# Layer norm of x in transposed form, from a second layout of x

## What was changed

The host hands in a second copy of x, `x_t`, with features on the partitions. From batch 4 on, GpSimd writes only the two rows of each tile's mean and reciprocal deviation into MEANVAR (now 32 columns wide); VectorE turns them in 32x32 squares (LNT); SyncE stores them in DRAM (`ln_rows`), waits for that store, and spreads them over all 128 partitions (LNB); GpSimd subtracts and multiplies in transposed form (XN), and ScalarE reads XN from SBUF for HT. TensorE's transposes of x and the wait of HT for them remain only for batches 0 to 3. The statistics of a batch are taken one period earlier (batch 5's before the first period), and the rows are turned one period ahead of their use. SyncE's loop over periods is unrolled.

```diff
-DVE_AT = dict(turn=0, statistics=5, y=2)
+DVE_AT = dict(turn=0, statistics=5, y=2, rows=2)
...
+            def load_turned(b):
+                wait(sp, xhat_ready, b.count(1, 1 - RING))
+                sp.dma_start(XT[b.slot][:, :, :], x_t[b.known]).then_inc(xt_loaded[b.slot], 16)
+            def store_rows(b):
+                sp.wait_ge(rows_turned, b.known - FIRST_X + 1)
+                sp.dma_start(ln_rows[b.pair].rearrange("j (g p) -> g j p", p=SQUARE), LNT[:, :]).then_inc(rows_stored, 16)
+            def spread_rows(b):
+                sp.wait_ge(rows_stored, 16 * (b.known - FIRST_X + 1))
+                sp.dma_start(LNB[:, b.pair, :, :, :].rearrange("p t n q -> p (t n q)"),
+                             ln_rows[b.pair, 0:2 * TILES].rearrange("j p -> (j p)").unsqueeze(0).to_broadcast(
+                                 [EMB, 2 * TILES * LANES])).then_inc(rows_loaded[b.pair], 16)
...
                     swap(prep)
+                if later.exists():                       # later = b + 5
+                    store_rows(later)
+                    load_turned(later)
+                    spread_rows(later)
...
                     max_rows(following)
...
-            def normalise(b):                            # GpSimd, b + 4
-                wait(pool, stats_ready, b.count(1, 1))
-                wait(pool, xhat_ready, b.count(1, 0))
...
-                pool.tensor_tensor(CENTRED[:, :, :], xs, mv[:, :, 0].unsqueeze(2).to_broadcast([LANES, TILES, EMB]),
-                                   ALU.subtract).then_inc(ln_step, 1)
...
-                wait(pool, xT_ready, b.count(1, 0))
-                pool.tensor_tensor(XH[:, :, :], CENTRED[:, :, :], SCALER[:, :].unsqueeze(2).to_broadcast([LANES, TILES, EMB]),
-                                   ALU.mult).then_inc(xhat_ready, 1)
+            def normalising_rows(b):                     # GpSimd, b + 5
+                wait(pool, stats_ready, b.count(1, 1))
+                mv = MEANVAR[:, b.pair, 0:TILES, 1]
+                pool.tensor_tensor(VAR[:, b.pair, :], mv, CONST[:, 1, 0:TILES], ALU.add).then_inc(ln_step, 1)
+                wait(pool, ln_step, b.count(1, 1 - FIRST_X))
+                pool.tensor_tensor(mv, VAR[:, b.pair, :], CONST[:, 0, 0:TILES], ALU.pow).then_inc(rows_ready, 1)
+            def normalise_turned(b):                     # GpSimd, b + 4
+                wait(pool, rows_loaded[b.pair], b.in_pair(16) - 16 * FIRST_X // 2)
+                wait(pool, xt_loaded[b.slot], b.in_slot(16) - 16)
+                pool.tensor_tensor(CENT[:, :, :], XT[b.slot][:, :, :], LNB[:, b.pair, :, 0, :], ALU.subtract).then_inc(centred, 1)
+                wait(pool, centred, b.count(1, 1 - FIRST_X))
+                wait(pool, hT_ready, b.count(1, 0))
+                pool.tensor_tensor(XN[:, :, :], CENT[:, :, :], LNB[:, b.pair, :, 1, :], ALU.mult).then_inc(xhat_ready, 1)
...
             def modulate(b):
-                wait(act, xT_ready, b.count(1, 1))
+                if b.known is not None and b.known < FIRST_X:
+                    wait(act, xT_ready, b.count(1, 1))
+                    normed = P[:, 0:SEQ]
+                else:
+                    wait(act, xhat_ready, b.count(1, 1))
+                    wait(act, v_ready, b.count(1, 0))
+                    normed = XN[:, :, :].rearrange("p t q -> p (t q)")
...
+            def turn_rows(b):                            # VectorE, b + 5, step 2
+                wait(dve, rows_ready, b.count(1, 1 - FIRST_X))
+                wait(dve, rows_stored, b.count(16, -16 * FIRST_X))
+                dve.transpose(LNT[:, :], MEANVAR[:, b.pair, :, :].rearrange("p t n -> p (t n)")).then_inc(rows_turned, 1)
...
-                tail, prep, ahead = b.plus(-1), b.plus(3), b.plus(5)
+                tail, prep, later, ahead = b.plus(-1), b.plus(3), b.plus(5), b.plus(6)
...
+            dve.wait_ge(meanvar_set, 1)
+            turn_rows(Batch(0, FIRST_X))
+            measure(Batch(0, FIRST_X + 1))
             iteration(Batch(0, 0))
...
-                    if ahead.exists() and s == PE_AT["turn_x"]:
-                        turn_x(ahead)
```

More of the change, by code:

```diff
@@ L34 @@
 FIRST_X = 4
-PE_AT = dict(qk=0, values=(3, 5, 7), last_values=1, turn_y=2, turn_y_back=3, v=4, turn_max=5, out=6, turn_x=7, gates=3)
+SQUARE = 32
+PE_AT = dict(qk=0, values=(3, 5, 7), last_values=1, turn_y=2, turn_y_back=3, v=4, turn_max=5, out=6, gates=3)
 ACT_AT = dict(copy_ot=1, copy_yt=3, copy_v=4, copy_mt=5, copy_o=6, modulate=7)
-DVE_AT = dict(turn=0, statistics=5, y=2)
+DVE_AT = dict(turn=0, statistics=5, y=2, rows=2)
 LAST = BATCHES - 1
@@ L74, in in_slot, with in_pair @@
         return self.turn * each + (self.k // RING + 1) * each
+    def in_pair(self, each):
+        return self.turn * (RING // 2 * each) + (self.k // 2 + 1) * each
     def early(self):
@@ L83, in wait, with adaln_block @@
         engine.wait_ge(sem, value)
-def adaln_block(nc: bass.Bass, x, wq, wk, wv, wo, rope, eye, pick, c_t, wmod, k0, k1, k2, scales, gate_rows, out):
+def adaln_block(nc: bass.Bass, x, wq, wk, wv, wo, rope, eye, pick, c_t, wmod, k0, k1, k2, scales, x_t, gate_rows, ln_rows, out):
     f32, f32r, bf16, u8 = mybir.dt.float32, mybir.dt.float32r, mybir.dt.bfloat16, mybir.dt.uint8
@@ L122, in adaln_block @@
         BN = sb("BN", [LANES, TILES, 6])
-        MEANVAR = sb("MEANVAR", [LANES, 2, TILES, 2])
+        MEANVAR = sb("MEANVAR", [LANES, 2, SQUARE // 2, 2])
         CONST = sb("CONST", [LANES, 3, GROUP])
@@ L127, in adaln_block @@
         ONE = sb("ONE", [LANES, 2])
-        SCALER = sb("SCALER", [LANES, TILES])
-        CENTRED = sb("CENTRED", [LANES, TILES, EMB])
         XH = sb("XH", [LANES, TILES, EMB])
+        XT = [sb(f"XT{r}", [EMB, TILES, LANES]) for r in range(RING)]
+        LNT = sb("LNT", [LANES, SQUARE])
+        LNB = sb("LNB", [EMB, 2, TILES, 2, LANES])
+        CENT = sb("CENT", [EMB, TILES, LANES])
+        XN = sb("XN", [EMB, TILES, LANES])
         HT = sb("HT", [EMB, SEQ])
@@ L200, in adaln_block @@
         swapped = sem("swapped")
+        xt_loaded = [sem(f"xt_loaded{r}") for r in range(RING)]
+        rows_loaded = [sem(f"rows_loaded{n}") for n in range(2)]
+        meanvar_set, rows_ready, rows_turned, rows_stored, centred = (
+            sem("meanvar_set"), sem("rows_ready"), sem("rows_turned"), sem("rows_stored"), sem("centred"))
         q_ready, k_ready, v_ready, v_copied = sem("q_ready"), sem("k_ready"), sem("v_ready"), sem("v_copied")
@@ L331, in iteration @@
             def iteration(b):
-                prep, following = b.plus(3), b.plus(1)
+                prep, following, later = b.plus(3), b.plus(1), b.plus(5)
                 if prep.exists():
-                    if b.known is None or prep.known >= RING:
+                    if prep.known >= RING:
                         clear_max_rows(prep)
                     swap(prep)
+                if later.exists():
+                    store_rows(later)
+                    load_turned(later)
+                    spread_rows(later)
                 if b.known == 0:
@@ L345, in _ @@
                 whole_stack(Batch(0, n))
+            load_turned(Batch(0, FIRST_X))
             max_rows(Batch(0, 0))
+            store_rows(Batch(0, FIRST_X))
+            spread_rows(Batch(0, FIRST_X))
             sp.wait_ge(norow_set, 1)
[L348 to L352, removed]
+            for b in range(BATCHES):
                 iteration(Batch(0, b))
@@ L377, in deviation @@
                 wait(pool, xhat_ready, b.known - 1)
-                pool.tensor_tensor(VAR[:, b.pair, :], MEANVAR[:, b.pair, :, 1], CONST[:, 1, 0:TILES], ALU.add).then_inc(var_ready, 1)
+                pool.tensor_tensor(VAR[:, b.pair, :], MEANVAR[:, b.pair, 0:TILES, 1], CONST[:, 1, 0:TILES], ALU.add).then_inc(var_ready, 1)
                 pool.wait_ge(var_ready, b.known + 1)
                 pool.tensor_tensor(RSTD[:, b.pair, :], VAR[:, b.pair, :], CONST[:, 0, 0:TILES], ALU.pow).then_inc(rstd_ready, 1)
-            def normalise(b):
+            def normalising_rows(b):
@@ L384, in normalise @@
                 wait(pool, stats_ready, b.count(1, 1))
-                wait(pool, xhat_ready, b.count(1, 0))
-                mv = MEANVAR[:, b.pair]
-                pool.tensor_tensor(VAR[:, b.pair, :], mv[:, :, 1], CONST[:, 1, 0:TILES], ALU.add).then_inc(ln_step, 1)
-                xs = X[:, b.known, :, :] if b.known is not None else X[:, bass.ds(b.number(), 1), :, :].rearrange("p o t e -> p (o t) e")
-                pool.tensor_tensor(CENTRED[:, :, :], xs, mv[:, :, 0].unsqueeze(2).to_broadcast([LANES, TILES, EMB]),
-                                   ALU.subtract).then_inc(ln_step, 1)
@@ L391, in normalise @@
-                wait(pool, ln_step, b.count(3, 1 - 3 * FIRST_X))
-                pool.tensor_tensor(SCALER[:, :], VAR[:, b.pair, :], CONST[:, 0, 0:TILES], ALU.pow).then_inc(ln_step, 1)
-                wait(pool, ln_step, b.count(3, 3 - 3 * FIRST_X))
-                wait(pool, xT_ready, b.count(1, 0))
```

(26 more changed lines are left out.)

## The program it belongs to

```python
mod = (_silu(L0_c) @ L0_wmod).reshape(16, 6, 1, -1)   # sa, ca, ga, sb, cb, gb
h = _layernorm(x, axis=-1) * (1 + ca) + sa             # (x - m) / sqrt(v + 1e-5)
x = x + ga * attention(h, w_q, w_k, w_v, w_o)          # 16 heads of 8, rotary q and k
h = _layernorm(x, axis=-1) * (1 + cb) + sb
x = x + gb * ffn(h)                                    # three layers of +1/-1 weights, 128-512-512-128
```

## The kernel as it stood

| | us |
|---|---|
| median of three runs (353.24 to 355.39) | 354.24 |
| the profiled execution's own time | 353.63 |
| its span | 351.8 |
| busy over the span: PE 319.1, DVE 269.3, ACT 224.7, POOL 195.4 | |
| busy in 103.05 to 170.00 (66.95 us, five periods): PE 64.42, DVE 59.58, ACT 53.50, POOL 51.55 | |
| landing of a DMA, median: SWAPPED<-TURNED 2.0, ST<-MROW 2.1, ST<-QKP 2.5 | |

### Its profile

The page is one execution under the profiler, slowest core; times in us unless marked ns, Lnnn a source line. Parts: engine busy times, 40 slices in busy tenths (PEclk is TensorE's granted clock), DMA queues, the critical chain, the costliest instruction groups (busy, mean ns, idle before and its releaser), DMA issues.

```text
span 351.8 us, 8631 instructions
## 1 busy us (share of the span) xinstructions
PE 319.1 (91%) x2873; PEld 191.1 (54%) x2873; DVE 269.3 (77%) x442; ACT 224.7 (64%) x450; POOL 195.4 (56%) x312
## 2 busy tenths in 40 slices
PE   2763799999999999999999999999989999999995
PEld 2640344445554444544554544445567878888883
DVE  3869798898898898899899899876356676677452
ACT  3250378787787787787787787876634645454442
POOL 4667656956966966969999968812112133023100
PEclk9986699999999999999999999999999999999998
DMA  6964054425325325225224244000000000000000
GB/s 193 298 137 104 10 173 114 105 47 122 89 62 125 79 58 131 70 64 133 69 70 122 50 101 101 9 9 3 0 0 32 7 22 30 30 0 30 30 32 30
DMA packets 39676, 25.43 MB, mean 72 GB/s; under 512 B 4048, under 2 KB 39264, under 8 KB 39520
## 3 DMA queue, kind: packets, MB, share of 16 engines
q1 hardware_dynamic: 39200, 24.80, 27.2%
q10 hardware_dynamic: 448, 0.27, 0.4%
HBM read 5.12 MB, written 2.11 MB: 21 GB/s over the span
## 4 chain that ended last, share of the span: by engine, by line
PE 68%; POOL 8%; DVE 7%; issue 6%; ACT 6%; DMA 3%; ACTq 0%; SPq 0%; DVEq 0%; POOLq 0%
PE OT L1152 14%; PE S L1118 11%; PE S L1271 8%; PE S L1272 8%; PE P L1080 4%; DVE NMAX L838 4%; PE S L1106 3%; PE P L1185 2%; PE P L1169 2%; ACT OTS L630 2%; PE P L1281 2%; PE S L1261 2%; PE P L1282 2%; PE P L1093 2%; ACT HT L598 2%
## 5 line engine op out<-in xcount | busy, mean ns | idle before, releaser
L838 DVE TENSOR_REDUCE NMAX<-S 128x4 f32<-128x1024 f32 x128 | 154.4, 1221 | 22.4 <-PE S L1106 20.6
L625 ACT ACTIVATE PT<-S 128x512 f32<-128x512 f32 x256 | 139.1, 600 | 20.9 <-PE S L1118 19.4
L1106 PE MATMUL S<-ST 64*128 64x256 bf16 x512 | 83.7, 282 | 7.2 <-DVE NMAX L838 6.9
L1118 PE MATMUL S<-ST 64*128 64x256 bf16 x512 | 84.5, 275 | 4.3 <-ACT PT L625 2.0
L1152 PE MATMUL OT<-PT,VS 128*32 128x256 f32 x1024 | 68.5, 385 | 0.2 <-ACT PT L625 0.2
L929 DVE SCALAR_TENSOR_TENSOR LO<-S,HI 128x512 fp32r<-128x512 f32 x64 | 41.9, 688 | 31.3 <-ACT HI L688 30.4
L1118 PEld LDWEIGHTS S<-ST 64*128 64x128 bf16 x512 | 33.0, 94 | 45.9 <-ACT PT L625 30.5
L1271 PE MATMUL S<-HI,W 128*128 128x512 f32 x128 | 51.8, 404 | 0.4 <-DVE LO L929 0.4
L688 ACT ACTIVATE HI<-S 128x512 fp32r<-128x512 f32 x56 | 30.8, 604 | 33.0 <-PE S L1272 31.0
L1272 PE MATMUL S<-LO,W 128*128 128x512 f32 x128 | 50.5, 395 | 0.0
L1152 PEld LDWEIGHTS OT<-PT,VS 128*32 128x32 f32 x1024 | 26.7, 109 | 24.9 <-issue 13.1
(11 more groups left out here) (129 smaller groups left out, 473.6 us busy)
## 6 DMA issues: line engine op xcount, KB each, us to landing
ST<-QKP SPq DMA_DIRECT2D x94, 128.0 KB, 2.5
SWAPPED<-TURNED SPq DMA_DIRECT2D x52, 64.0 KB, 2.0
out<-OUT SPq DMA_DIRECT2D x8, 256.0 KB, 2.1
X<-in_x SPq DMA_DIRECT2D x1, 1024.0 KB, 9.3
ST<-MROW SPq DMA_DIRECT2D x16, 64.0 KB, 2.1
GA<-gate_rows SPq DMA_DIRECT2D x1, 1024.0 KB, 4.5
ST<-NOROW SPq DMA_DIRECT2D x12, 64.0 KB, 2.1
ROPE<-in_rope SPq DMA_DIRECT2D x1, 512.0 KB, 4.0
```

The lines of the kernel that those rows point to most:

```text
L625: act.activation(PT[:, h % (2 * QUAD), :, :], S2[h % 2][:, :, :], ACT.Exp).then_inc(exp_ready, 1)
L838: dve.tensor_reduce(NMAX[:, b.pair, :, :, j].rearrange("p t a -> p a t"), S1[j % 2][:, :, :, :], AX.X, ALU.max, negate=True).then_inc(max_ ...
L1106: ins = pe.matmul(S1[j % 2][:, a, t, :], rows[:, 0, t * LANES:(t + 1) * LANES], rows[:, 1, :], start=True, stop=True)
L1118: ins = pe.matmul(S2[h % 2][:, t, :], rows[:, 1, t * LANES:(t + 1) * LANES], rows[:, 0, :], start=True, stop=True)
```

## On the chip

The kernel needs nearly the same time, 0.42% more.

The changed kernel is 0.4% slower: 356.28 us median of 20 runs (354.11 to 357.64) against 354.54 us of the kernel before in 20 runs on the same chips, a ratio of 1.0042 with a 95% interval of 1.0025 to 1.0059. Forecast were 348.0 us.

The account below looks back on a forecast made before the run. TensorE was taken to hold the chain over the twelve periods, 64.42 us busy in 66.95 us. The sum was 354.24 - 6.7 (about 0.56 us a period) + 0.5 (prologue) = 348.0 us, range 345.0 to 352.0.

Parts of the forecast that it names:

- The gain per period: On TensorE's chain, 0.38 us of transposes and 0.2 us waiting go: about 0.56 us a period, 6.7 us over twelve.
- The prologue: Before iteration 0 VectorE also measures batch 5 and turns rows; at most about 0.5 us comes onto the path.
- The store, the spread and the load of x run a batch ahead: In each period these transfers precede their use by a batch; the sum has no term for them.
- The prediction's own way to slower: SyncE's queue stops for rows' store; shifted scores start 1 us late in twelve periods, about 359 us; slower: 0.08.
- of the same price: On GpSimd, four operations are swapped for four of the same sizes, with no cost in the sum.

## Afterwards

### Why the prediction was wrong

**The main cause.** The change loses once, in the first of its periods, more than the steady periods win. It put the store of the layer norm's rows, a wait for its landing, a 128 KB load and a 256 KB spread on SyncE's queue ahead of the one 1 MB load of the gate rows, and the next batch's maximum rows come after that load. The gate load then took 8.2 us instead of 4.5 us, the maximum rows landed 5.7 us after their issue instead of 2.1 us, and TensorE idled 3.43 us for them; y was first turned 6.90 us later than before. With the gate load put ahead of the rows' store and the spread behind the maximum rows, in that one period and with every transfer kept, the kernel went from 1.0042 times the time before to 0.9897 times (0.9858 to 0.9935), by the medians of all runs from 356.28 to 352.28 us, and was faster than the kernel before. Which of the two moves gave back how much was not taken apart.

This fits the Trainium skill, "DMA: Bandwidth & Descriptors", section "Queues, rings and completion order", which says that a transfer's semaphore increment lands only after every earlier write from the same DMA engine. The trace agrees: the maximum rows, issued 2.7 us after the gate load, landed at 56.9 us, right after its 56.7 us. In the kernel before they were issued as far behind it and landed at 51.9 us, after its 51.6 us; so it is the gate load, 1.45 us later in its start and 3.7 us longer, that made them late.

**The gain per period: right.** The prediction took 0.38 us of transposes and about 0.2 us of waiting for HT off TensorE's chain, 0.56 us a period. The steady period fell by 0.68 us, from 13.46 to 12.78 us; ScalarE's write of HT no longer waited and the projection found it ready. Its wait for HT had been 2.1 us in eleven periods, 0.19 us each, so the 0.2 us was right as well; where the rest of the 0.68 us comes from is not shown. In the nine periods after the first turning of y this gave 5.53 us; 9 x 0.56 would be 5.04 us.

**The prologue: charged too much.** At most 0.5 us was charged for the statistics and the turn moved there. They took 0.44, 0.25 and 0.20 us of VectorE, as estimated, and nothing of it came onto the path: the first shifted scores came 0.50 us earlier than before.

**The step that failed** is "The store, the spread and the load of x run a batch ahead": it took transfers that are early for their own reader to be free, and put nothing for them into the sum, where they made the first turning of y 6.90 us late. They are not free for what stands behind them in the same queue. The prediction's own way to slower named this queue and the maximum rows, but as a delay in each of twelve periods by slow small packets, at 359 us. It did not look at what else was in the queue in the first period, where the gate load stood. In the changed kernel's steady periods the same order did no harm: the maximum rows were issued about 2 us behind the spread (158.14 and 160.09 us in one period) and TensorE did not wait. It is not harmless in itself: with the weights unpacked later, and with the order changed in the first period alone, they came 0.37 us behind the spread in one later period, landed after 3.0 us, and TensorE waited 1.17 us and 1.94 us for them.

**A part of the loss came by the clock.** In the first period of the changed kernel TensorE was busy for 0.36 us of 1.2 us, waiting 0.84 us for VectorE's work on the gates, and the granted clock of the next 3.7 us was 0.54, near the lower of its two levels, 1.2 and 2.4 GHz, against 1.00 before; after the idle 3.43 us it was 0.59 over 6.6 us. The stretch from the first shifted scores to the first turning of y grew by 7.4 us (18.29 to 25.69 us). With the gate load first and the spread behind the maximum rows it took 20.88 us, 4.8 us less, although the clock was at the lower level there until 50.5 us. With the gates' work a step sooner as well it took 19.5 us, and with the spread behind the maximum rows in every period too 19.0 us. How much of the loss the gates' work caused is not shown: in two of the four runs with that work a step sooner the clock was 0.50 from 44.5 to 47.5 us all the same, and that step alone, with the queue as in the changed kernel, gained nothing measurable (355.87 us).

**The late periods.** The prediction also counted 0.56 us in each of the two periods behind the tenth and the eleventh turning of y. From the tenth to the thirteenth turning the change lost 1.17 us instead: 0.70 us in the first of these three periods, 0.03 us in the second and 0.44 us in the third. In the first GpSimd was busy for 13.27 of 13.88 us (12.63 of 13.18 us before). It unpacks feed-forward weights there, and its two passes of the layer norm, which the prediction took to be of the same price, now take 0.73 us each instead of 0.61 us. With the unpacking moved away the second of these periods fell from 13.59 to 12.90 us, but the first stayed at 13.86 us, with a wait for the maximum rows in place of GpSimd's; with the spread behind the maximum rows it stayed at 13.91 us, TensorE waiting 0.67 us for GpSimd and 0.49 us for the maximum rows. Neither move alone shortened that period, and taking both away in one kernel was not tried. The 0.44 us of the third, where GpSimd was busy for 9.20 of 12.81 us, stays open.

With the order mended, the gates' work a step sooner and the spread last in every period the kernel took 349.44 us, 0.9879 of the time before (0.9828 to 0.9931). That is close to the 348.0 us forecast, but it is another kernel than the one forecast, with the gates' work moved as well, and no test of the sum.

### What to carry to other kernels

A transfer issued early for its reader can still be late for the transfer behind it: when a change adds transfers to a queue, list what stands after them in every period, the first and the last too, and not in the steady one alone. A single large load is the first suspect, since here a small one issued behind it landed right after it, before the change and after. And look for the one-off loss when a steady gain can be seen in the trace but the total does not show it: comparing the start of the same instruction period by period finds it in a few rows.

### What the runs showed of the hardware that was not expected

GpSimd's work can hold up a small VectorE instruction. In the changed kernel GpSimd's subtraction for batch 4 waits for the spread and so falls into VectorE's work on the gates, and one instruction there, 0.17 us before, took 0.73 us. VectorE's timeline:

```profile
43.80 0.18 DVE L860 TENSOR_SCALAR GATE<-GATE 128x32 f32<-128x32 f32 x1
43.89 0.73 DVE L861 TENSOR_SCALAR GATE<-GATE 128x32 f32<-128x32 f32 x1
```

GpSimd's timeline of the same kernel:

```profile
43.87 0.72 POOL L426 TENSOR_TENSOR CENT<-XT,LNB 128x256 f32<-128x256 f32 x1 [3.64 <-DMA LNB<-ln_rows]
```

It ended within 0.03 us of that subtraction. With the gate load first it happened twice (0.62 and 0.69 us, beside GpSimd passes at 43.64 and 44.44 us), and with the gates' work a step sooner, clear of GpSimd, no such instruction took over 0.19 us. The Trainium skill, "GPSIMD Engine Reference", section "Specifications", says that GpSimd shares its SBUF interfaces with VectorE and contends with some of its instructions; these rows agree that it can, and do not show which kinds of instruction it holds up.

GpSimd's passes over 128x256 elements took 0.61 us with one operand spread from one value per row, and 0.73 us with two full operands: the change kept the number of GpSimd's operations but not their price.

Spreads from DRAM in short rows kept the DMA engines as busy here as one in long rows and moved far less. In the kernel before, the gate load (rows of 8 KB) moved 295 to 475 GB/s from 48.0 to 50.5 us at a DMA share of 0.81 to 1.13. With the gate load cut in two, the spread in rows of 2 KB and 128 KB of gates in rows of 1 KB moved 86 to 217 GB/s from 49.5 to 52.0 us at a share of 0.81 to 1.03. The two stretches differ in more than the length of the rows, so that it is the length is likely and not shown.
